# A vision layer with token selection, attention and a mixture of experts: image sums on TensorE, tanh written out, and another order of the first loads

## The chip, the cores and the metric

The kernel runs on one core of a Trainium2 chip. The metric is device time in microseconds for one execution.

## The reference, cut to what matters

`x` holds 16 images of 4 groups, 128 tokens (C) and 256 numbers (D). A selection weights the 4 groups of each image and adds them up; attention over the 128 tokens of an image with 16 heads and a relative position bias follows, then a mixture of 8 experts, of which each token takes two. Both have a layer norm ahead and a residual. The change concerns the selection:

```python
w = x.sum(axis=1).mean(axis=2)                    # per image: 128 numbers
h = gelu(w @ w1.T + b1)                           # 32 hidden, tanh form
w = softmax((h @ w2.T + b2).reshape(B, C, G).transpose(2, 0, 1), axis=0)
h = einsum('bgcd,gbc->bcd', x, w)
h = h + attention(layernorm(h))                   # scores + rel_emb[buckets]
h = h + experts(layernorm(h))                     # top 2 of 8, exact gelu
```

## The kernel before

All arithmetic is float32. Each engine has a program of its own, written out by hand; semaphores join them, so the order on an engine is the order of the code. Tokens lie on the 128 partitions. `xw2` holds the 16 images (a megabyte for two) and later takes the experts' second weights.

**Start.** SP issues the four attention weights (into `prob`, used as room) and images 0 to 3. TensorE makes the bias of all relative positions by a product (L706); ScalarE copies it out of PSUM into `rel_rows` (L529), writes it to `rel_dram`, and copies it back in four pieces (L535) of overlapping rows, 256 KB each, into `kbd`. SP issues images 4 to 15 once the rows are written. TensorE turns the weights (`psS`, `psP`; L715), DVE evacuates them, and when all four pieces are in, TensorE multiplies them by a mirrored identity (L728) and DVE keeps them as `relb`.

**Selection.** The images 0 to 3 are handled first, 4 to 15 together later. For 0 to 3 DVE sums each image (L1020) into `xsum`; for the others GpSimd folds four images at a time in halves down to 16 columns (`fold_images`, L446, six additions each) and DVE adds up the rest (L1239). Then come one product by `w1` (`select_hiddens`, L735), one activation of ScalarE (`Gelu_apprx_tanh`, L542), the product by `w2` (`select_logits`, L741) and a softmax over the groups (`select_weights`). `select_groups` adds the weighted groups of an image (L551, L1072) into `h_all`.

**Steps.** Image by image, a software pipeline of steps, one function `step(i, ...)` per engine: in step i the front works on image i (projection L773, scores L796, bias and row minimum on DVE L1094, exponentials on ScalarE), the back on image i-1 (transposes L806, values L816), the late part on image i-2, and `select_groups` and the first normalisation (`first_norm`, L1059, after `rstd`, a power taken on GpSimd, L404) on image i+1. `mask_keys` (L256) spreads the keys over the heads into `kbd`, in two halves. In steps 0 to 2 DVE does both; from step 3 on GpSimd does the second. The images 4 to 15 are selected between steps 1 and 3. After the steps the experts work through 39 tiles of 128 rows; the change leaves them as they are.

Of the kernel before, what the change touches and what calls it, by code (L numbers as in the profile page):

```python
# [17 lines left out]
ALU = mybir.AluOpType  # L18
ACT = mybir.ActivationFunctionType
AX = mybir.AxisListType  # L20

P = 128
# [23 lines left out]
FOLD = 16  # L46
# [15 lines left out]
def vit_layer_kernel(nc, x, tok_w1, tok_b1, tok_w2, tok_b2, Wq, Wk, Wv, Wo, rel_emb,  # L62
# [8 lines left out]
    with ExitStack() as ctx:  # L71
# [33 lines left out]
        tb1 = sb("tb1", [TOKH, 1])  # L105
# [44 lines left out]
        mirror = xn1[:, 0:P]  # L150

        w2T_tok = sel[0:TOKH, 0:G * P]
        w1T_tok = sel[:, 512:512 + TOKH]
        tl, te = sel[:, 576:576 + G * B], sel[:, 640:640 + G * B]
        xsum, tmx, tsm, trc = (sel[:, 704 + i * B:704 + (i + 1) * B] for i in range(4))
        tokh = sel[0:TOKH, 768:768 + B]
        padrecs = sel[:, 800:800 + LROWS * META]
        folded = sel[:, 1540:1540 + B * FOLD]
# [26 lines left out]
        small_in, relemb_in = sem("small_in"), sem("relemb_in")  # L185
        relrow_out = sem("relrow_out")
# [10 lines left out]
        setup_sb = sem("setup_sb")  # L197
        rel_ps = sem("rel_ps")
        rel_sb = sem("rel_sb")
        xsum_ok, xpart, xpart_ok = sem("xsum_ok"), sem("xpart"), sem("xpart_ok")  # L200
        tokh_ps, tokh_sb = sem("tokh_ps"), sem("tokh_sb")
# [27 lines left out]
        GATE_N = 9  # L229
        MASKS_AT, COUNTED_AT = 3, 8  # L230
# [42 lines left out]

        block = ctx.enter_context(nc.Block())
# [3 lines left out]
        def _(sp):  # L278
            for t, w in enumerate((Wq, Wk, Wv, Wo)):
                sp.dma_start(chunks(w_raw[t], DC, D), w.rearrange("(c p) i -> p c i", p=P)) \  # L280
                    .then_inc(small_in, 16)
            for b in range(B):
                if b == NG:
                    sp.wait_ge(relrow_out, 16)
                sp.dma_start(x_v[:, b], x[b].rearrange("g c d -> c g d")).then_inc(x_in[b // NG], 16)
# [78 lines left out]
        def _(pool):  # L364
# [6 lines left out]
            pool.wait_ge(gp_const, 6)  # L371
# [8 lines left out]
                .then_inc(gp_const, 1)  # L380
            pool.iota(pad_slot, pattern=[[1, LROWS]], base=0, channel_multiplier=LROWS) \
# [9 lines left out]
            pool.wait_ge(gp_const, 10)  # L391
# [26 lines left out]
            def step(i, front=True, late=True, nxt=True, batch=None, half=0):  # L418
# [3 lines left out]
                if front and later(i, 2):  # L422
                    mask_keys(pool, i, 1)
# [11 lines left out]
            fold_steps = [0]  # L435

            def fold_images(n):

                pool.wait_ge(x_in[n], 16 * NG)
                if n > 1:  # L440
                    pool.wait_ge(xpart_ok, n - 1)
                src, w = chunks(xw2[:, n * NG * G * D:(n + 1) * NG * G * D], NG, G * D), G * D // 2
                part_sums = chunks(fold, NG, w)
                while w >= FOLD:
                    dst = part_sums[:, :, 0:w] if w > FOLD else chunks(folded, B, FOLD)[:, n * NG:(n + 1) * NG]
                    i = pool.tensor_tensor(dst, src[:, :, 0:w], src[:, :, w:2 * w], ALU.add)  # L446
                    if w > FOLD:
                        i.then_inc(xpart, 1)
                        fold_steps[0] += 1
                        pool.wait_ge(xpart, fold_steps[0])  # L450
                        src = part_sums
                    w //= 2
                i.then_inc(xpart_ok, 1)

            fold_images(1)
            rstd_of(0, ln1, 3, ln1_pow)
            fold_images(2)
            step(0, late=False)
            fold_images(3)
            pool.wait_ge(xpart_ok, 3)  # L460
# [6 lines left out]
                               pattern=[[1, E], [-1, E]], channel_multiplier=0).then_inc(gp_late, 1)  # L467
            for i in range(1, NG + 2):
                step(i, late=i > 1)
# [45 lines left out]
        def _(act):  # L515
# [93 lines left out]
            def step(i, u, front=True, back=True, late=True, nxt=True, batch=None):  # L609
# [6 lines left out]
                if back:  # L616
                    pT_evac(i - 1, 0)
                    pT_evac(i - 1, 1)
                    exp(i - 1, 1 - u, 3)
# [762 lines left out]
```

## Time and profile before

| | us |
|---|---|
| median of 3 runs | 606.8 |
| lowest and highest | 606.23, 610.23 |
| the profiled execution, its own time | 608.99 |
| its span, first to last instruction | 606.4 |

The span contains 519.1 us in which TensorE is busy (86%), 271.6 of ScalarE, 249.7 of DVE and 223.6 of GpSimd. Engines are named as in the profile: PE is TensorE's matmul, PEld its weight load, DVE VectorE, ACT ScalarE, POOL GpSimd, SP the engine that issues most DMAs; a q behind a name is that engine's queue. A group "out<-in" names tiles, with L and a line of the kernel before. An execution is 2.6 us longer than its span.

### The profile page before, as it was taken

What the parts mean: (1) busy time and instruction counts of PE and PEld (TensorE: products, weight loads), DVE (VectorE), ACT (ScalarE), POOL (GpSimd) and SP (SyncE); (2) the same over time, 40 slices, a digit from 0 to 9 for tenths busy, and PEclk for the clock granted to TensorE, in tenths of its full rate; (3) what the DMA queues carried; (4) which work ended last, traced back from release to release, by engine and by line L of the source; (5) the groups of instructions that cost most, each with busy time, mean ns of one, the idle gap of its engine ahead of it and who ended that gap; (6) DMA issues with size and microseconds to landing.
All of it is one profiled execution on the core that took longest, in us unless ns stands there. A gap on an engine that the chain in (4) does not pass through costs nothing.

```text
span 606.4 us, 12723 instructions
## 1 busy us (share of the span) xinstructions
PE 519.1 (86%) x3490; PEld 422.9 (70%) x3491; DVE 249.7 (41%) x1076; ACT 271.6 (45%) x1003; POOL 223.6 (37%) x198
## 2 busy tenths in 40 slices
PE   2335898999988998897689999999999999999980
PEld 1113566666755665564589999999999999999970
DVE  1468766777766776664221231111111111111110
ACT  1011886887775877676324433333333333333310
POOL 2269302222354235435123346433333333333321
PEclk9667888999998999898699999999999999999995
DMA  7942000220203020305556656666666666666614
GB/s 247 319 156 70 2 18 23 84 88 19 89 19 88 17 87 18 89 18 153 189 175 176 177 171 174 175 179 181 185 185 189 191 182 174 177 174 174 177 24 147
DMA packets 50853, 78.51 MB, mean 129 GB/s; under 512 B 10384, under 2 KB 39328, under 8 KB 50624
## 3 DMA queue, kind: packets, MB, share of 16 engines
q1 hardware_dynamic: 39104, 66.28, 33.7%
q0 software_dynamic: 8592, 10.58, 10.3%
q10 hardware_dynamic: 3120, 1.23, 0.9%
q8 instruction: 15, 0.25, 0.2%
q14 instruction: 22, 0.18, 0.1%
HBM read 68.27 MB, written 11.90 MB: 132 GB/s over the span
## 4 chain that ended last, share of the span: by engine, by line
PE 49%; issue 25%; POOL 12%; DMA 5%; DVE 2%; ACT 1%; another core or an unknown queue 1%; ACTq 1%; SPq 0%; POOLq 0%; DVEq 0%
PE psVO L954 21%; PE psS L942 12%; PE psP L942 11%; POOL fold L446 5%; POOL kbd L256 3%; POOL rstd L404 2%; POOL meta_dram L413 2%; DMA xw<-in_x 2%; PE psQK L930 2%; DMA fold<-xn_dram,sel 1%; PE psQK L773 1%; ACT prob L590 1%; DMA rel_dram<-prob 1%; DVE prob L1094 1%
## 5 line engine op out<-in xcount | busy, mean ns | idle before, releaser
L954 PE MATMUL psVO<-xw,prob 128*128 x624 | 141.9, 380 | 0.8 <-DVE fold L1313 0.8
L954 PEld LDWEIGHTS psVO<-xw,prob 128*128 128x128 f32 x624 | 115.5, 190 | 15.9 <-issue 1.2
L491 POOL DMA_INDIRECT sum_dram<-fold,sel x39 | 62.1, 1592 | 166.7 <-DMA sel<-meta_dram 122.9
L590 ACT ACTIVATE prob<-prob,smin 128x128 f32<-128x128 f32 x256 | 99.5, 394 | 11.8 <-DVE smin L1094 10.4
L678 ACT ACTIVATE prob<-psS,b1T 128x128 f32<-128x128 f32 x160 | 45.6, 369 | 98.5 <-PE psS L942 93.5
L404 POOL TENSOR_TENSOR rstd<-ve,minus_half 128x1 f32<-128x1 f32 x32 | 29.8, 932 | 145.9 <-DVE ve L1055 145.9
L678 ACT ACTIVATE prob<-psP,b1T 128x128 f32<-128x128 f32 x152 | 43.3, 373 | 85.2 <-PE psP L942 81.4
L942 PEld LDWEIGHTS psS<-fold,w1c 128*128 128x128 f32 x640 | 76.8, 197 | 1.9 <-DVE fold L1308 1.0
L942 PE MATMUL psS<-fold,w1c 128*128 128x128 f32 x640 | 77.4, 281 | 0.6 <-DVE fold L1308 0.6
L796 PE MATMUL psS<-kbd,qkT 128*128 128x512 f32 x128 | 70.5, 636 | 5.9 <-DVE smin L1094 4.6
L942 PEld LDWEIGHTS psP<-fold,w1c 128*128 128x128 f32 x608 | 70.7, 192 | 3.0 <-DVE fold L1308 2.1
L942 PE MATMUL psP<-fold,w1c 128*128 128x128 f32 x608 | 71.1, 275 | 1.9 <-DVE fold L1308 1.9
L1094 DVE CUSTOM_DVE_ANT_0 prob<-psS,relb 128x128 f32<-128x128 f32 x256 | 58.5, 286 | 27.2 <-PE psS L796 21.8
L1313 DVE TENSOR_TENSOR fold<-psVO,relb 128x256 f32<-128x256 f32 x39 | 16.6, 425 | 121.8 <-PE psVO L954 121.8
L1308 DVE COPY fold<-psQK 128x256 f32<-128x256 f32 x39 | 16.5, 424 | 103.5 <-PE psQK L930 103.4
L579 ACT COPY pT<-psP 128x512 f32<-128x512 f32 x64 | 36.0, 588 | 29.6 <-PE psP L806 29.5
L590 ACT ACTIVATION_READ_ACCUMULATOR prob<-prob,smin 128x1 f32 x256 | 49.2, 192 | 0.0
L773 PE MATMUL psQK<-x1T,wT 128*128 128x128 f32 x256 | 39.3, 317 | 8.2 <-ACT x1T L559 7.4
L482 POOL DMA_INDIRECT fold<-xn_dram,sel x39 | 39.0, 1001 | 15.8 <-issue 12.0
L773 PEld LDWEIGHTS psQK<-x1T,wT 128*128 128x128 f32 x256 | 36.2, 225 | 10.9 <-ACT x1T L559 8.0
L806 PEld LDWEIGHTS psP<-ident,prob 128*128 128x128 f32 x256 | 31.7, 150 | 12.4 <-issue 11.5
L806 PE MATMUL psP<-ident,prob 128*128 128x128 f32 x256 | 39.7, 291 | 0.6 <-ACT prob L590 0.6
(161 smaller groups left out, 569.8 us busy)
## 6 DMA issues: line engine op xcount, KB each, us to landing
w1c<-in_L_ffn_W SPq DMA_DIRECT2D x39, 1024.0 KB
xw<-in_x SPq DMA_DIRECT2D x16, 512.0 KB, 9.5
xw<-in_L_ffn_W SPq DMA_DIRECT2D x8, 1024.0 KB
sum_dram<-h_all SPq DMA_DIRECT2D x17, 128.0 KB
xn_dram<-xn SPq DMA_DIRECT2D x16, 128.0 KB
out<-sum_dram SPq DMA_DIRECT2D x4, 512.0 KB, 5.7
kbd<-rel_dram ACTq DMA_DIRECT2D x4, 256.0 KB, 9.5
relb<-in_L_ffn_b SPq DMA_DIRECT2D x1, 1024.0 KB, 5.5
```

The source lines that it names most:

```text
L404: pool.tensor_tensor(rstd[i][:, :], ve[i][:, :], minus_half[:, :], ALU.pow) \
L482: pool.indirect_dma_start(out=xs[j % 2], out_offset=None, in_=xn_dram.ap()[0:EARLY_B * S if j < EARLY else N_TOK, :], in_offset=bass.Indir ...
L491: pool.indirect_dma_start(out=sum_dram.ap()[0:EARLY_B * S if j < EARLY else N_TOK + P, :], out_offset=bass.IndirectOffsetOnAxis(ap=row_no[ ...
L579: act.copy(pT[c % 2][:, :], psP[c % 2][:, :]).then_inc(pT_sb, 1)
L590: i = act.activation(blk, blk, ACT.Exp, bias=smin[:, k:k + 1], scale=-1.0, accum_out=ssum[:, k:k + 1])
L678: i = act.activation(hT[u][:, c * P:(c + 1) * P], hidden_ps[u][c // 4][:, c % 4 * P:(c % 4 + 1) * P], ACT.Gelu, bias=b1T[:, bass.ds(e * HC ...
L773: i = pe.matmul(psQK[:, (t * DC + oc) * S:(t * DC + oc + 1) * S], wT[t][:, ic * D + oc * P:ic * D + oc * P + P], x1T[:, ic * S:(ic + 1) * ...
L796: pe.matmul(psS[c % 2][:, :], qkT[:, w * S:(w + 1) * S], kbd[:, c * CH * S:(c + 1) * CH * S], start=True, stop=True).then_inc(s_ps, 1)
L806: i = pe.transpose(psP[c % 2][:, n * S:(n + 1) * S], pr[:, h * S:(h + 1) * S], ident[:, :])
L942: i = pe.matmul(hidden_ps[u][c // 4][:, c % 4 * P:(c % 4 + 1) * P], w1c[u][:, d * H + c * P:d * H + (c + 1) * P], xsT[:, d * P:(d + 1) * P ...
L954: i = pe.matmul(psVO[:, 0:D], hT[u][:, c * P:(c + 1) * P], xw2[:, bass.ds(e * (HC * D) + c * D, D)], start=(c == 0), stop=(c == HC - 1))
L1094: i = dve.tensor_tensor_reduce(prob[u % 2][:, h * S:(h + 1) * S], psS[c % 2][:, n * S:(n + 1) * S], relb[:, h * S:(h + 1) * S], 1.0, HIGHE ...
```

## The change

The three halves of the change are these. **Image sums:** the fold on GpSimd and both reductions on DVE are gone. TensorE multiplies the images themselves by `w1` and adds up groups and column halves in PSUM: `image_sums(n, k)` takes four images, each into its own block of 32 PSUM partitions, in 32 matmuls of 128 columns. DVE adds up the 128 columns (`hidden_start`), which now stand on partitions as 4 images x 32 hidden. `w2` is turned four times side by side (`tok_w2_wide`), and `z_wide` holds zeros for the images that a block does not belong to. **Activation:** gelu in its tanh form is written out: five small DVE operations, a tanh on ScalarE, two more on DVE. Exp and tanh come from one table load at the start. **Loads:** images 0 to 3 are issued ahead of the weights; the bias rows are copied by DVE; two of the four bias pieces are issued by SP and two by ScalarE; images 4 to 15 are issued when all four are in. Besides, ScalarE evacuates the weights, DVE's bias rows come after the first normalisation, and GpSimd masks the second half of the keys in steps 0 to 2 too.

SP's queue at the start, before:

```order
L280 DMA prob<-in_L_attn_Wq 128x2x256
L280 DMA prob<-in_L_attn_Wk 128x2x256
L280 DMA prob<-in_L_attn_Wv 128x2x256
L280 DMA prob<-in_L_attn_Wo 128x2x256
L285 DMA xw<-in_x 128x4x256 x16
```

And now:

```order
L289 DMA xw<-in_x 128x4x256 x4
L294 DMA prob<-in_L_attn_Wq 128x2x256
L294 DMA prob<-in_L_attn_Wk 128x2x256
L294 DMA prob<-in_L_attn_Wv 128x2x256
L294 DMA prob<-in_L_attn_Wo 128x2x256
L279 DMA kbd<-rel_dram 128x4x128 x2
L289 DMA xw<-in_x 128x4x256 x12
```

Four images moved to the head of the queue, and two bias pieces stand ahead of the other twelve. TensorE from its first product to the projection of image 0, before (`sel` holds the selection's small tiles, `fold` and `xn` the mirrored identity):

```order
L706 MATMUL psG<-prob 16x255
L715 MATMUL psS<-ident,prob 128x128 x8
L715 MATMUL psP<-ident,prob 128x128 x8
L718 MATMUL psQK<-ident,prob 128x32
L719 MATMUL psQK<-ident,prob 128x64
L721 MATMUL psVO<-ident,prob 32x128 x4
L728 MATMUL psS<-kbd,xn 128x512 x2
L728 MATMUL psP<-kbd,xn 128x512 x2
L735 MATMUL psG<-sel 32x4
L741 MATMUL psG<-sel 128x4 x4
L753 MATMUL psQK<-ident,xn 128x128 x2
L773 MATMUL psQK<-x1T,wT 128x128 x8
```

And now:

```order
L712 MATMUL psCX<-ident,prob 128x32
L715 MATMUL psVO<-ident,fold 128x128 x4
L726 MATMUL psG<-xw,sel 32x128 x32
L734 MATMUL psS<-ident,prob 128x128 x8
L742 MATMUL psG<-sel 128x4 x4
L734 MATMUL psP<-ident,prob 128x128 x8
L756 MATMUL psS<-kbd,fold 128x512 x2
L756 MATMUL psP<-kbd,fold 128x512 x2
L760 MATMUL psCX<-ident,prob 128x64
L770 MATMUL psQK<-ident,xn 128x128 x2
L790 MATMUL psQK<-x1T,wT 128x128 x8
```

The selection's products moved from behind the bias products (L728, now L756) to ahead of them. TensorE from the last scores of step 0 into step 1, before:

```order
L796 MATMUL psS<-kbd,qkT 128x512
L773 MATMUL psQK<-x1T,wT 128x128 x8
L806 MATMUL psP<-ident,prob 128x128 x8
L784 MATMUL psVO<-wT,x1T 128x256 x2
L816 MATMUL psCX<-pT,v_s 32x128 x4
```

And now:

```order
L813 MATMUL psS<-kbd,qkT 128x512
L726 MATMUL psG<-xw,sel 32x128 x32
L790 MATMUL psQK<-x1T,wT 128x128 x8
L823 MATMUL psP<-ident,prob 128x128 x8
L801 MATMUL psVO<-wT,x1T 128x256 x2
L726 MATMUL psG<-xw,sel 32x128 x32
L833 MATMUL psCX<-pT,v_s 32x128 x4
```

Two calls of the image sums (L726) stand there; a third stands between steps 1 and 2. The diff, cut to its core (the fold and the old functions that it removes are printed above):

```diff
+        mirror = fold[:, 1024:1024 + P]
+        tok_w2_wide = fold[:, 0:G * P]
...
+        Z_N = 7
+        ZCOL, TLCOL = P, 2 * P + 64
...
+        def load_mirror(eng, c):
+
+            eng.dma_start(chunks(rel_mirror[:, c * CH * S:(c + 1) * CH * S], CH, S),
+                          bass.AP(rel_dram, (c // 2 * HPC + c % 2) * (NREL + 1),
+                                  [(1, P), (2 * (NREL + 1), CH), (1, S)])).then_inc(rel_in, 16)
...
+            for b in range(NG):
+                load_x(b)
             for t, w in enumerate((Wq, Wk, Wv, Wo)):
...
+            sp.wait_ge(relrow_out, 16)
+            for c in range(NCH // 2, NCH):
+                load_mirror(sp, c)
+            sp.wait_ge(rel_in, 16 * NCH)
+            for b in range(NG, B):
+                load_x(b)
...
-                if front and later(i, 2):
+                if front:
                     mask_keys(pool, i, 1)
...
+            act.wait_ge(dv_const, 2)
+            act.activation(z_tanh[:, NG - 1:NG], minus_half[:, :], ACT.Exp)
+            act.wait_ge(rel_sb, 1)
+            act.dma_start(rel_dram.ap()[:, 0:NREL], rel_rows).then_inc(relrow_out, 16)
+            for n in range(NG):
+                act.dma_start(tb1[n * TOKH:(n + 1) * TOKH, :], tok_b1.unsqueeze(1)).then_inc(tokb_in, 16)
...
+            act.wait_ge(relrow_out, 16)
+            for c in range(NCH // 2):
+                load_mirror(act, c)
...
+            def wT_evac(t):
+                act.wait_ge(setup_ps, t + 3)
+                act.copy(wT[t][:, :], (psS + psP)[t][:, :]).then_inc(wT_sb, 1)
+
+            def select_tanh(n, k):
+
+                act.wait_ge(z_step, Z_N * n + 5)
+                act.activation(z_tanh[:, 0:k], z_in[:, 0:k], ACT.Tanh, scale=float(np.sqrt(2 / np.pi))) \
+                    .then_inc(z_act, 1)
...
-            select_hidden(0, 0, NG)
+            select_tanh(0, 1)
+            wT_evac(0)
+            wT_evac(1)
             select_exps(0, 0, NG)
+            wT_evac(2)
             first_group(0)
+            wT_evac(3)
             x1T_evac(0)
...
+            def image_sums(n, k):
+
+                pe.wait_ge(x_in[n], 16 * NG)
+                pe.wait_ge(tokw_sb, 2)
+                pe.wait_ge(rel_sb, 1)
+                for half in range(D // P):
+                    for g in range(G):
+                        for m in range(NG):
+                            i = pe.matmul(psG[m * TOKH:(m + 1) * TOKH, ZCOL + k * P:ZCOL + (k + 1) * P], w1T_tok[:, :],
+                                          x_v[:, n * NG + m, g, half * P:(half + 1) * P],
+                                          start=(half == 0 and g == 0), stop=(half == D // P - 1 and g == G - 1))
+                i.then_inc(z_ps, 1)
...
+                if sums:
+                    image_sums(2, 1)
...
             step(0, 0, back=False, late=False)
-            step(1, 1, late=False)
-            select_hiddens(1, NG, B)
-            pe.wait_ge(tokh_sb, 2)
+            image_sums(1, 0)
+            pe.wait_ge(b1T_sb, 1)
+            step(1, 1, late=False, sums=True)
+            image_sums(3, 2)
             step(2, 0)
...
+            dve.wait_ge(rel_ps, 1)
+            dve.tensor_copy(rel_rows, psG[0:HEADS, 0:NREL]).then_inc(rel_sb, 1)
...
+            def hidden_start(n, k):
+
+                dve.wait_ge(z_ps, 3 * n + 1)
+                at = Z_N * n
+                dve.tensor_reduce(z_sum[:, 0:k], chunks(psG[:, ZCOL:ZCOL + k * P], k, P), AX.X, ALU.add) \
+                    .then_inc(z_step, 1)
...
+            def hidden_end(n, k):
+
+                dve.wait_ge(z_act, n + 1)
...
+                dve.tensor_tensor(chunks(z_wide[:, 0:k * NG], k, NG), over(z_gelu[:, 0:k], NG),
+                                  under(own_image, k), ALU.mult).then_inc(z_step, 1)
...
-                    if not later(i, 2):
-                        mask_keys(dve, i, 1)
...
+            hidden_start(0, 1)
+            hidden_end(0, 1)
             select_weights(0, 0, NG)
             select_groups(0)
             first_norm(0)
+            bias_rows()
             step(0, 0, back=False, late=False)
             step(1, 1, late=False)
...
+            dve.wait_ge(z_ps, B // NG)
+            hidden_start(1, NG - 1)
+            step(2, 0, hidden=True)
```

## Rows read from the trace of the kernel before

**Rows 1.** Windows: us, busy us of PE, PEld, DVE, ACT, POOL, granted clock, DMA share, GB/s.

```profile
40.00:50.00 10.00, 4.14 (x18) 3.74 (x19) 7.56 (x5) 0.78 (x2) 9.54 (x6) 0.50 0.00 0
...
110.00:120.00 10.00, 9.29 (x72) 5.63 (x71) 7.21 (x34) 7.51 (x29) 3.91 (x3) 1.00 0.08 27
```

**Rows 2.** Waits from 0 to 46 us: total us, times, longest.

```profile
PE psQK L753 <- DVE xn L1059: 10.1, 1, 10.1
...
PE psS L728 <- DMA kbd<-rel_dram: 9.9, 1, 9.9
```

**Rows 3.** Order of time, 0 to 42 us: start, duration, instruction, idle before.

```profile
4.01 1.02 PE L706 MATMUL psG<-prob 32*16 32x255 f32 x2 [4.01 <-DMA prob<-in_L_attn_rel_emb]
...
8.24 0.33 ACTq L531 DMA_DIRECT2D rel_dram<-prob  x1
...
17.76 4.40 DVE L1020 TENSOR_REDUCE sel<-xw 128x4 f32<-128x4096 f32 x1
...
27.04 3.78 PE L728 MATMUL psS<-kbd,xn 128*128 128x512 f32 x4 [9.93 <-DMA kbd<-rel_dram]
...
33.64 0.23 PE L735 MATMUL psG<-sel 128*32 128x4 f32 x2
...
34.21 1.05 PE L741 MATMUL psG<-sel 32*128 32x4 f32 x8 [0.34 <-ACT sel L542]
...
40.71 4.48 POOL L446 TENSOR_TENSOR fold<-xw 128x2048 f32<-128x2048 f32 x1
40.84 4.51 DVE L1059 TENSOR_SCALAR xn<-h_all,mv,rstd 128x256 f32<-128x256 f32 x1 [0.77 <-POOL rstd L404]
```

**Rows 4.** DMA issues: queue, count, KB each, median us to landing.

```profile
prob<-in_L_ffn_b ACTq DMA_DIRECT2D x1, 32.0 KB, 7.0
...
tb<-in_L_tok_b ACTq DMA_DIRECT2D x1, 2.0 KB, 5.3
...
rel_dram<-prob ACTq DMA_DIRECT2D x1, 15.9 KB, 4.9
```

**Rows 5.** Windows of the loads, columns as in rows 1.

```profile
12.00:13.50 1.50, 0.87 (x4) 0.90 (x5) 0.00 (x0) 0.00 (x0) 0.00 (x0) 1.00 0.97 343
13.50:15.00 1.50, 1.50 (x9) 1.50 (x8) 1.09 (x2) 0.00 (x0) 0.00 (x0) 1.00 0.37 108
...
25.00:27.00 2.00, 0.00 (x0) 0.00 (x0) 0.00 (x0) 0.00 (x0) 1.20 (x1) 0.50 1.11 337
```

**Rows 6.** The normalisations (L1059): ns shortest/median/longest, first and last start us.

```profile
L1059 DVE TENSOR_SCALAR xn<-h_all,mv,rstd x32: 377/414/4589, 40.8 to 307.1; 128x256 f32<-128x256 f32 x32
```

**Rows 7.** Order of time, TensorE in steps 0 and 1.

```profile
45.40 0.69 PE L753 MATMUL psQK<-ident,xn 128*128 128x128 f32 x2 [10.14 <-DVE xn L1059]
...
46.55 3.74 PE L773 MATMUL psQK<-x1T,wT 128*128 128x128 f32 x16 [0.46 <-ACT x1T L559]
...
62.99 2.32 PE L773 MATMUL psQK<-x1T,wT 128*128 128x128 f32 x16
```

**Rows 8.** The four bias copies (tile kbd), issue to landing.

```profile
DMA to landing us min/median/max: 5.8/9.5/12.2
```

**Rows 9.** Order of time, TensorE at the start of step 2 and in it.

```profile
75.87 0.23 PE L735 MATMUL psG<-sel 128*32 128x12 f32 x2 [1.45 <-DVE sel L1239]
76.98 3.40 PE L773 MATMUL psQK<-x1T,wT 128*128 128x128 f32 x16 [0.88 <-ACT sel L542]
...
83.20 0.43 PE L816 MATMUL psCX<-pT,v_s 128*32 128x128 f32 x8
83.56 0.66 PE L806 MATMUL psP<-ident,prob 128*128 128x128 f32 x4
```

**Rows 10.** Order of time in step 3: both masks and the normalisation beside them.

```profile
98.39 1.23 DVE L256 TENSOR_TENSOR kbd<-qkT,hmask 128x1024 f32<-128x1024 f32 x1
...
99.99 1.89 POOL L256 TENSOR_TENSOR kbd<-qkT,hmask 128x1024 f32<-128x1024 f32 x1
...
101.17 0.87 DVE L1059 TENSOR_SCALAR xn<-h_all,mv,rstd 128x256 f32<-128x256 f32 x1
```

More of the change, by code:

```diff
@@ L45 @@
 LROWS = (E * REGION + P) // P
-FOLD = 16
 META = 4
@@ L467, in _ @@
                                pattern=[[1, E], [-1, E]], channel_multiplier=0).then_inc(gp_late, 1)
+            rstd_of(0, ln1, 3, ln1_pow)
+            step(0, late=False)
             for i in range(1, NG + 2):
@@ L607, in x2T_evac, with step @@
                 act.copy(x2T[:, :], psG[:, 0:DC * S]).then_inc(x2T_sb, 1)
-            def step(i, u, front=True, back=True, late=True, nxt=True, batch=None):
+            def step(i, u, front=True, back=True, late=True, nxt=True, batch=None, tanh=False):
                 if nxt:
@@ L647, in _ @@
             step(1, 1, late=False)
-            select_hidden(1, NG, B)
-            step(2, 0)
+            step(2, 0, tanh=True)
             select_exps(1, NG, B)
@@ L719, in _, with select_logits @@
[L719 to L723 removed]
+            def select_logits(n, a, b):
+                pe.wait_ge(z_step, Z_N * (n + 1))
+                pe.wait_ge(tokw_sb, 3)
+                for g in range(G):
+                    i = pe.matmul(psG[:, TLCOL + g * B + a:TLCOL + g * B + b], w2T_tok[:, g * P:(g + 1) * P],
+                                  z_wide[:, 0:b - a], start=True, stop=True)
+                i.then_inc(tl_ps, 1)
@@ L738, in select_logits @@
-            def select_logits(n, a, b):
-                pe.wait_ge(tokh_sb, n + 1)
-                for g in range(G):
-                    i = pe.matmul(psG[:, 288 + g * B + a:288 + g * B + b], w2T_tok[:, g * P:(g + 1) * P],
-                                  tokh[:, a:b], start=True, stop=True)
-                i.then_inc(tl_ps, 1)
+            pe.wait_ge(small_in, 16 * 3)
+            pe.wait_ge(tokw_sb, 2)
+            pe.transpose(psCX[:, 64:64 + E * HC], b1_raw, ident[0:E * HC, 0:E * HC]).then_inc(setup_ps, 1)
@@ L861, in ranks, with step @@
                           start=False, stop=True).then_inc(rank_ps, 1)
-            def step(i, u, front=True, back=True, late=True, nxt=True, batch=None):
+            def step(i, u, front=True, back=True, late=True, nxt=True, batch=None, sums=False):
                 if front:
@@ L1191, in rows, with step @@
                 dve.tensor_copy(pos[:, bass.ds(g * (NG * TOPK), NG * TOPK)], pos_f[:, :]).then_inc(pos_ok, 1)
-            def step(i, u, front=True, back=True, late=True, nxt=True, done=None, gate=None, place=None):
+            def step(i, u, front=True, back=True, late=True, nxt=True, done=None, gate=None, place=None, hidden=False):
                 if nxt:
```

171 lines of the change are left out of this document (72 added, 99 removed).

## The prediction

> **What bounds the kernel now.** I read the windows first, then the waits, then the instructions in order of time. In the windows the reader is to see that the first 60 us are not like the rest: from 40 to 50 us TensorE is busy for 4.14 us of 10, at a granted clock of 0.50 (1.2 GHz), and no DMA moves; from 110 to 120 us it is busy for 9.29 of 10 at 1.00 (2.4 GHz) [rows 1]. So the question is how early step 0 can start, and what steps 0 to 2 cost.
>
> In the waits up to 46 us, TensorE waits 9.9 us for the bias copies and then 10.1 us for the first normalised image [rows 2]. The order of time shows why [rows 3]. The bias rows are sent to memory at 8.24 us; with the 4.9 us that they take to land [rows 4] the copies back start at 13.1 us, yet TensorE's bias products begin at 27.04 us only. SP issues images 4 to 15 at the moment at which ScalarE issues the copies, and from 25 to 27 us the DMA engines still move 337 GB/s [rows 5]. DVE has the image sums ready at 17.76 + 4.40 = 22.2 us, but the product that wants them is queued on TensorE behind the bias products and runs at 33.64. Then 7.2 us of selection lead to the first normalisation at 40.84 us. It takes 4.51 us: it ends at 45.35, just after GpSimd's fold (40.71 + 4.48 = 45.19). The median of its 32 executions is 0.414 us, the longest 4.589 [rows 6]; that longest one is image 1's, beside the next fold. Step 0 begins with TensorE's transposes at 45.40 us [rows 7].
>
> **The change, part by part.** The sum is made against the profiled execution: 608.99 us, of which 606.4 is span and 2.6 lies around it. It is 2.2 us above the median of 606.8, to which the gain is applied at the end.
>
> *First loads.* Images 0 to 3 go ahead of the four weights on SP; the bytes are the same 3.4 MB. The engines move 343 GB/s up to 13.5 us and 108 after it [rows 5], so all of it has landed by about 13.5 us, and images 0 to 3, the first two thirds, by about 11 (an estimate from these two rows).
>
> *Bias copies.* The copy of the bias rows out of PSUM moves to DVE and no longer waits behind ScalarE's nine DMA issues and a table load. The product ends at 5.03 us [rows 3], so the write is issued at about 5.6 instead of 8.24 and the copies start at 10.5 us, two on ScalarE's queue and two on SP's, behind the rest of the first loads. Images 4 to 15 wait until all four have landed. From 13.5 us on, 1.05 MB at the 337 GB/s of rows 5 are 3.1 us; with some 2 us to land I take 19 us. The ends: one copy took 5.8 us at best and 12.2 at worst [rows 8], so 17 to 24 us.
>
> *Image sums on TensorE.* A call is 32 matmuls in column blocks, eight sets of four. The nearest row is the context product: four matmuls with the same 32-column blocks and 128 moving columns begin at 83.20 us, and TensorE's next group begins at 83.56 [rows 9], so 0.36 us a set. Eight sets are 2.9 us; bounds are 1.9 (sets that overlap by a third) and 5.8 (half the clock). The clock is 1.00 up to 15 us [rows 5]: the first call runs from 11 to 14 us.
>
> The Trainium skill (TensorEngine Tiling (Array Packing), Tiling Modes) counts four tiles in the 128x32 mode, and they execute in parallel. By it a set costs one full-width matmul: 2.32 / 8 = 0.29 us by the projection of rows 7, so 2.3 us a call, and the forecast would be 1 to 2 us lower.
>
> *Selection of images 0 to 3.* Seven operations of DVE on one column and a tanh replace a product and an activation. In rows 3 fifteen operations lie between 34.21 and 40.84 us, 0.44 us each with their waits and the large ones among them; these eight are small, and I take 1.8 us for them (3.5 at the most): 15.8 us. The eight transposes of Wq and Wk ahead of the logits take 2 x 0.66 us [rows 9] from 14 us, beside that. The logits to the first normalisation took 40.84 - 34.21 = 6.6 us: normalised at 22.4 + 0.4 = 22.8 us. The hidden layer's biases are DMAs issued by 8.4 us that take 5.3 to land [rows 4], in time.
>
> *Start of step 0.* The four bias products took 33.64 - 27.04 = 6.6 us at a clock of 0.50. From 19 us they end at 25.6, later than the selection; b1's transpose behind them waits for nothing, since its load, issued at about 12 us, takes 7.0 [rows 4]. Step 0 starts at 26.0 us instead of 45.40: **-19.4 us**. The ends are 24 (full clock) and 31 (latest copies).
>
> *Step 0.* The stalled normalisation gives back 4.589 - 0.414 = 4.2 us. TensorE comes straight from the bias products, so I take step 1's 2.32 us for the projection instead of 3.74 [rows 7]: 1.4. Against that, masking the second half of the keys moves from DVE to GpSimd in steps 0 to 2. Step 3 shows the price [rows 10]: GpSimd needs 1.89 us for what DVE does in 1.23, and DVE's normalisation beside it takes 0.87 and ends only after GpSimd has. In steps 0 and 1 the normalisation follows DVE's mask at once: 1.23 + 1.89 + 0.41 = 3.5 us where two masks and it are 2.46 + 0.41 = 2.9. That is +0.7 a step (bounds -1.2 and +1.9). Together **-4.9 us**.
>
> The Trainium skill (SBUF — State Buffer, Who interferes with whom) has this as a rule, and it speaks against the change: a VectorE operation with two SBUF inputs and a GpSimd operation that reads SBUF exclude each other, and the later one blocks until the first is done. Rows 10 agree, and whichever goes first the same 3.5 us comes out.
>
> *Image sums in steps 0 to 2.* Call 1 stands between steps 0 and 1 on TensorE, where x1T comes late from ScalarE: 2.0 of its 2.9 us, by my estimate. Call 2 stands inside step 1: 2.5. Call 3 takes the place of the old second product, around which TensorE stood still for 1.45 + 0.23 + 0.88 = 2.6 us [rows 9]: +0.3. Together **+4.8 us** (bounds 1 and 14). The images set no limit: 6.3 MB at 337 GB/s from 19 us are in by 40, and call 3 runs at about 50.
>
> *Rest.* Masking in step 1: +0.7. In step 2 two table loads of ScalarE are gone, and the projection that took 3.40 us [rows 9] may run nearer to 2.3, against seven small DVE operations and a tanh: **-0.6**. GpSimd's 18 folds cost nothing more, since what waited for them is counted. That ScalarE now evacuates the weights costs nothing: it has no other work until 33 us but DMA issues, which end by about 15.
>
> Sum: -19.4 - 4.9 + 4.8 + 0.7 - 0.6 = **-19.4 us**, which from 606.8 gives 587.4; I say **588 us**.
>
> **The rivals.**
> *The bias copies stay the bound.* If they need alone what they need now, 27.04 - 13.1 = 13.9 us, they land at 24.4, step 0 starts 5 us later, and the time is 593. For it: a copy moves pieces of 512 bytes whatever else runs. Against it: the engines moved 337 GB/s with copies and images mixed.
>
> *The column blocks do not overlap (slower).* If the 32 matmuls run one after the other at the projection's 0.29 us, a call takes 9.3 us, 6.4 more: step 0 starts 6.4 later and three more calls add 6.4 each, 588 + 25.6 = 614. It is slower than before from a call of 2.9 + 19 / 4 = 7.7 us on. Against it stands the 0.36 us for four.
>
> *The clock stays at half* through the start and steps 0 and 1: the projection gives nothing back and each of three calls costs 2.9 more, 588 + 1.4 + 8.7 = 598. For it: TensorE still has gaps before 19 us, and 0.50 held from 40 to 50 us.
>
> *The gain is given back later.* If something behind step 2 had a time of its own (the last images, the experts' weights), the end would not move: 606. Against it: no byte moves from 40 to 50 us, so no load is behind there.
>
> **How the numbers follow.** Forecast, 583 to 592: 0.66. Late copies: 0.15. Half clock: 0.11. Serial blocks: 0.03. Given back: 0.04, and 0.01 for the unforeseen, slower too. The range from 581 (copies at 17 us, full clock, 1.9 us a call) to 598 takes in the first three. 1% is 6 us, about what a measurement of this kernel can tell from no change. Faster by over 1%: 0.92; within 1%: 0.04; slower: 0.04.
>
> **What the profile after would show.** Bias products from about 19 us, image 0's transposes at about 26, calls of the image sums of about 3 us, the first two normalisations at 0.4 and 2.3 us, and the expert phase starting some 19 us earlier. The prediction is wrong if a call takes over 6 us, the copies land after 25 us, or steps 0 to 2 lose what the start gained.

## The result and the profile after

| | before, us | after, us |
|---|---|---|
| median, 10 runs each on one chip | 608.5 | 584.16 |
| lowest and highest | 605.29, 611.23 | 581.52, 586.37 |
| the profiled execution and its span | 608.99, 606.4 | 584.43, 582.7 |
| TensorE busy in the span | 519.1 | 520.6 |
| GpSimd busy in the span | 223.6 | 200.5 |

The ratio is 0.9602, with a 95% interval of 0.9574 to 0.9629: 24.3 us less, where 19.4 were forecast. TensorE is busy for as long as before, so on balance the gain is time in which it stood still: 87.3 us of the span before, 62.1 after.

Line numbers are now those of the kernel after: image sums L726, the weights' transposes L734, logits L742, bias products L756, transposes of the normalised image L770, projection L790, scores L813, normalisations L1105. Its order of time up to step 1 answers to [rows 3, 7, 9]. The trace records each of these products twice, so 32 matmuls are x64.

```profile
6.64 0.32 ACTq L520 DMA_DIRECT2D rel_dram<-prob  x1
10.24 2.82 PE L726 MATMUL psG<-xw,sel 128*32 128x128 f32 x64
11.98 0.92 SPq L279 DMA_DIRECT2D kbd<-rel_dram  x2
...
15.63 1.05 PE L742 MATMUL psG<-sel 128*128 128x4 f32 x8 [0.95 <-DVE sel L1061]
...
19.22 3.50 PE L756 MATMUL psS<-kbd,fold 128*128 128x512 f32 x4 [1.61 <-DMA kbd<-rel_dram]
...
22.17 0.41 DVE L1105 TENSOR_SCALAR xn<-h_all,mv,rstd 128x256 f32<-128x256 f32 x1 [0.70 <-POOL rstd L424]
22.56 1.88 PE L756 MATMUL psP<-kbd,fold 128*128 128x512 f32 x4
24.57 0.44 PE L770 MATMUL psQK<-ident,xn 128*128 128x128 f32 x2
25.47 2.05 PE L790 MATMUL psQK<-x1T,wT 128*128 128x128 f32 x16 [0.46 <-ACT x1T L556]
...
30.00 1.89 POOL L259 TENSOR_TENSOR kbd<-qkT,hmask 128x1024 f32<-128x1024 f32 x1
30.14 1.90 DVE L1105 TENSOR_SCALAR xn<-h_all,mv,rstd 128x256 f32<-128x256 f32 x1 [0.53 <-POOL rstd L424]
...
35.13 1.96 PE L726 MATMUL psG<-xw,sel 128*32 128x128 f32 x64
37.02 2.05 PE L790 MATMUL psQK<-x1T,wT 128*128 128x128 f32 x16
```

The reader is to see three things. The bias products begin at 19.22 us instead of 27.04. The selection is done beside them: the normalised image is there at 22.58 us, and nothing waits for it. The projection of image 1 follows at 37.02 us, where it stood at 62.99 [rows 7].

The wait of 10.1 us for the first normalised image [rows 2] has gone; TensorE's longest waits from 24 to 67 us are now these (us in total, times, longest):

```profile
PE psQK L779 <- DVE srcw L1153: 1.5, 1, 1.5
PE psS L813 <- DVE smin L1138: 1.4, 1, 1.4
PE psS L813 <- DVE kbd L259: 1.3, 1, 1.3
```

The windows answer to [rows 1, 5], with the same columns:

```profile
19.00:21.00 2.00, 1.78 (x2) 0.83 (x3) 1.75 (x4) 0.21 (x1) 0.00 (x0) 0.50 0.17 53
21.00:23.00 2.00, 2.00 (x5) 0.87 (x4) 1.16 (x4) 0.00 (x0) 0.58 (x1) 0.67 1.09 375
23.00:25.00 2.00, 2.00 (x7) 0.70 (x5) 1.91 (x4) 0.00 (x0) 0.00 (x0) 1.00 0.99 305
25.00:27.00 2.00, 1.54 (x14) 1.53 (x14) 1.37 (x5) 0.78 (x2) 0.00 (x0) 1.00 1.05 364
40.00:50.00 10.00, 10.00 (x144) 5.94 (x146) 6.85 (x33) 6.98 (x30) 3.22 (x2) 1.00 0.20 64
```

From 40 to 50 us TensorE is busy all the time at 2.4 GHz, where it had 4.14 us of 10 at 1.2. At 19 us it starts the bias products at 1.2 GHz and gets 2.4 in the middle of them. Images 4 to 15 are what moves at 305 to 375 GB/s from 21 us on, beside the products and step 0 rather than ahead of them.

Landmarks on TensorE (start, us) show where the 24 us come from:

| | before | after | difference |
|---|---|---|---|
| bias products | 27.04 | 19.22 | -7.8 |
| transposes of image 0 | 45.40 | 24.57 | -20.8 |
| projection of image 1 | 62.99 | 37.02 | -26.0 |
| of image 2 | 76.98 | 51.28 | -25.7 |
| of image 3 | 93.30 | 66.88 | -26.4 |
| of image 4 | 108.36 | 83.46 | -24.9 |
| end of the span | 606.4 | 582.7 | -23.7 |

The gain is complete at the projection of image 1; step 3 gives 1.5 us back, and the rest up to the end another 1.2, whose place no row here shows. Against the forecast of -19.4 the start brought 1.4 us more and steps 0 and 1 5.5; less these 2.7 and with 0.1 in step 2, that is the -23.7 of the span.

### The profile page after: what moved, and what is told of

It reads as the page before. It is cut to its first block, busy times and chain, and to the rows that moved or that the text cites. A ratio compares the mean times of both kernels' runs of the same rounds, so it can differ in the third digit from the quotient of the medians.

```text
span 582.7 us, 13228 instructions
## 1 busy us (share of the span) xinstructions
PE 520.6 (89%) x3742; PEld 424.8 (73%) x3743; DVE 235.5 (40%) x1083; ACT 268.1 (46%) x1003; POOL 200.5 (34%) x186
## 4 chain that ended last, share of the span: by engine, by line
PE 52%; issue 29%; POOL 9%; DVE 3%; DMA 2%; another core or an unknown queue 2%; ACT 2%; POOLq 0%; SPq 0%; DVEq 0%; ACTq 0%
PE psVO L972 22%; PE psS L960 12%; PE psP L960 11%; POOL kbd L259 4%; POOL rstd L424 2%; POOL meta_dram L433 2%; DMA fold<-xn_dram,sel 2%; PE psQK L948 2%; ACT prob L587 1%; PE psQK L790 1%; PE psP L823 1%; DVE prob L1138 1%; DMA sum_dram<-fold,sel 1%; PE psVO L844 1%
## 5 line engine op out<-in xcount | busy, mean ns | idle before, releaser
L587 ACT ACTIVATE prob<-prob,smin 128x128 f32<-128x128 f32 x256 | 99.5, 394 | 10.5 <-DVE smin L1138 7.6
L813 PE MATMUL psS<-kbd,qkT 128*128 128x512 f32 x128 | 69.5, 628 | 2.7 <-DVE smin L1138 1.4
L1359 DVE TENSOR_TENSOR fold<-psVO,relb 128x256 f32<-128x256 f32 x39 | 16.6, 425 | 121.9 <-PE psVO L972 121.9
L1354 DVE COPY fold<-psQK 128x256 f32<-128x256 f32 x39 | 16.6, 424 | 102.7 <-PE psQK L948 102.7
L790 PE MATMUL psQK<-x1T,wT 128*128 128x128 f32 x256 | 36.7, 302 | 7.6 <-ACT x1T L556 7.6
L790 PEld LDWEIGHTS psQK<-x1T,wT 128*128 128x128 f32 x256 | 33.2, 210 | 9.3 <-ACT x1T L556 7.2
```

What stands on the lines that cost most here:

```text
L587: i = act.activation(blk, blk, ACT.Exp, bias=smin[:, k:k + 1], scale=-1.0, accum_out=ssum[:, k:k + 1])
L790: i = pe.matmul(psQK[:, (t * DC + oc) * S:(t * DC + oc + 1) * S], wT[t][:, ic * D + oc * P:ic * D + oc * P + P], x1T[:, ic * S:(ic + 1) * ...
L813: pe.matmul(psS[c % 2][:, :], qkT[:, w * S:(w + 1) * S], kbd[:, c * CH * S:(c + 1) * CH * S], start=True, stop=True).then_inc(s_ps, 1)
```

## The experiments

All twelve ran in three sets, each beside the kernel before on one chip (medians 610.71, 610.0 and 608.7 us). A ratio is against the kernel before of its own set.

**The changed kernel again.** It ran unchanged in the first and third sets.

> The changed kernel once more, as the measure for the three others of this set. Every theory expects 584 us, a ratio of 0.960 to the kernel before, and image 0's transposes at 24.6 us.

> The changed kernel, as the measure for the three others of this set: a ratio of 0.959 to 0.960.

Measured: 586.29 us, 0.9586 [0.9557, 0.9616], and 582.4 us, 0.9579 [0.9556, 0.9601]. The ratio stands; what follows is held against it.

**Without the hold of images 4 to 15.**

```diff
-            sp.wait_ge(rel_in, 16 * NCH)
             for b in range(NG, B):
                 load_x(b)
```

> The changed kernel, but SP issues images 4 to 15 right behind its two bias copies and does not wait for all four copies. Theory (the copies were late because images shared the DMA engines): the last copy lands some 12 us after its issue at 12.0 us, as the slowest did in the kernel before, so the bias products start at about 24 us instead of 19.2, image 0's transposes at about 29.4, and the time is 4 to 5 us longer: 588 to 589 us. Rival (the pace of a copy is set by its pieces of 512 bytes, not by sharing): bias products still at 19 to 20 us and 584 us.

Measured: 588.96 us, 0.9649 [0.9621, 0.9678], 3.8 us more than the changed kernel of its set (0.0063 of 610.71; the two intervals leave 1.3 to 6.4, and the medians differ by 2.7). Of the four copies the slowest took 9.2 us, where it took 6.7 in the trace after. The order of time of this kernel:

```profile
21.90 3.78 PE L755 MATMUL psS<-kbd,fold 128*128 128x512 f32 x4 [2.77 <-DMA kbd<-rel_dram]
25.48 2.73 PE L755 MATMUL psP<-kbd,fold 128*128 128x512 f32 x4
28.34 0.44 PE L769 MATMUL psQK<-ident,xn 128*128 128x128 f32 x2
```

The products begin 3.3 us later than in the set's changed kernel (18.58) and take 6.3 us instead of 4.5, because the clock rises later in them (0.50 from 21 to 27 us). So the copies set the start of step 0, and the images delay them.

**Holding the images in the kernel before, and nothing else.**

```diff
-                    sp.wait_ge(relrow_out, 16)
+                    sp.wait_ge(rel_in, 16 * NCH)
```

> The kernel before with one line changed: images 4 to 15 are issued when all four bias copies have landed, not when the bias rows are written. Theory (the parts of the change need each other, since GpSimd's first power stands behind its first fold, and that waits for images 4 to 7): bias products at about 20 us instead of 27, but images 4 to 7 land at about 28 us, the fold ends at 38, the normalisation meets the next fold and step 0 starts at about 43.3 instead of 45.4 us: 2 us less, a ratio of 0.997. Rival (the late copies alone held up the start): step 0 starts at about 38 us, 7 us less, 0.988.

Measured: 609.62 us, 0.9987 [0.9967, 1.0008]: no difference, although the bias products begin at 18.95 us. The order of time of this kernel:

```profile
27.69 4.49 POOL L446 TENSOR_TENSOR fold<-xw 128x2048 f32<-128x2048 f32 x1 [22.04 <-DMA xw<-in_x]
32.26 5.20 POOL L446 TENSOR_TENSOR fold<-fold 128x1024 f32<-128x1024 f32 x4
...
37.81 0.58 POOL L404 TENSOR_TENSOR rstd<-ve,minus_half 128x1 f32<-128x1 f32 x1
38.37 4.48 POOL L446 TENSOR_TENSOR fold<-xw 128x2048 f32<-128x2048 f32 x1
38.50 4.51 DVE L1059 TENSOR_SCALAR xn<-h_all,mv,rstd 128x256 f32<-128x256 f32 x1 [1.06 <-POOL rstd L404]
...
43.07 0.69 PE L753 MATMUL psQK<-ident,xn 128*128 128x128 f32 x2 [17.17 <-DVE xn L1059]
```

The power for the first normalisation (`rstd`) stands on GpSimd's queue behind a whole fold, which now starts later since its images come later (27.69 us, where it was 25.80 in the kernel before); and the normalisation itself runs beside the next fold. TensorE waits 17.17 us. The wait for the copies became a wait for GpSimd. For the copies alone the hold is enough: with it the products begin 8.1 us earlier in this kernel; without it, but with everything else of the change, 5.1 us earlier (21.90).

**Without the folds, in the kernel before.** Five of the six additions of each fold are left out, so the sums of images 4 to 15 cover 32 of 1024 columns.

```diff
-                src, w = chunks(xw2[:, n * NG * G * D:(n + 1) * NG * G * D], NG, G * D), G * D // 2
-                part_sums = chunks(fold, NG, w)
+                src, w = chunks(xw2[:, n * NG * G * D:(n + 1) * NG * G * D], NG, G * D), FOLD
+                part_sums = chunks(fold, NG, G * D // 2)
```

> The kernel before, but GpSimd's folds are left out but for their last, smallest addition, so the sums of images 4 to 15 cover 32 of 1024 columns; loads, products and activations stay. Theory (GpSimd's folds hold up DVE's first two normalisations by 4.1 and 4.2 us): both take 0.41 us, step 0 starts at 41.3 instead of 45.4 and step 1 8 us earlier: 8 us less, 0.986. Rival (the stalls are hidden by other waits or given back by a slower clock): under 3 us, 0.995 to 1.

Measured: 600.86 us, 0.9848 [0.9823, 0.9873], 9.3 us less. The first two normalisations take 0.41 and 0.40 us instead of 4.51 and 4.59. Step 0 begins at 41.56 us.

**Both together, in the kernel before:** no folds, and the images held.

> Both of the last two edits in the kernel before: no folds (the sums of images 4 to 15 cover 32 of 1024 columns), and images 4 to 15 held until the bias copies have landed. Theory: bias products at about 20 us, first normalisation 13.8 us later as before, at 33.8, step 0 at 34.4 us, and the stall in step 0 gone as well: 15 us less, 0.975. What is then left to the changed kernel's 0.959, about 9 us, is the selection moved ahead of the bias products. Rival (the gain of the change lies in the selection alone): 8 us or less, as without the hold.

Measured: 591.34 us, 0.9694 [0.9661, 0.9727], 18.7 us less. The single effects (0.8 and 9.3) add up to 10.1, so nearly half of this exists only when both are there. The order of time of this kernel:

```profile
19.34 4.40 DVE L1020 TENSOR_REDUCE sel<-xw 128x4 f32<-128x4096 f32 x1
19.94 3.45 PE L728 MATMUL psS<-kbd,xn 128*128 128x512 f32 x4 [1.24 <-DMA kbd<-rel_dram]
...
32.24 0.41 DVE L1059 TENSOR_SCALAR xn<-h_all,mv,rstd 128x256 f32<-128x256 f32 x1 [0.77 <-POOL rstd L404]
32.70 0.69 PE L753 MATMUL psQK<-ident,xn 128*128 128x128 f32 x2 [6.05 <-DVE xn L1059]
```

TensorE still waits 6.05 us, for the selection that stands behind the bias products. In the changed kernel this wait is gone and step 0 begins 8.1 us earlier, at 24.57; the time is 5.6 us lower (24.3 against 18.7; the ratios come from two sets, and their intervals leave 3.0 to 8.2).

**The image sums without neighbours in different blocks.** The order of the loops is changed, so that eight matmuls of one image follow each other in the same block.

```diff
-                for half in range(D // P):
-                    for g in range(G):
-                        for m in range(NG):
+                for m in range(NG):
+                    for half in range(D // P):
+                        for g in range(G):
```

> The changed kernel, but the 32 matmuls of a call run image by image (eight in one column block, then eight in the next), so that neighbours share a block. Theory (a call is short because four blocks work side by side): 32 times 0.21 to 0.29 us are 6.8 to 9.3 us a call instead of 1.95; four calls, the first one partly hidden behind the bias copies, add 12 to 25 us: 0.98 to 1.00. Rival (the matmuls are short anyway, with or without the blocks): a call stays under 3 us and 0.96.

Measured: 599.08 us, 0.9839 [0.9798, 0.9881], some 14.5 us more than the changed kernel (0.0237 of 610.0, by the 0.9602 of the result). Its order of time:

```profile
27.52 0.44 PE L770 MATMUL psQK<-ident,xn 128*128 128x128 f32 x2 [1.39 <-DVE xn L1105]
...
39.17 5.95 PE L726 MATMUL psG<-xw,sel 128*32 128x128 f32 x64
45.05 2.05 PE L790 MATMUL psQK<-x1T,wT 128*128 128x128 f32 x16
...
61.43 5.95 PE L726 MATMUL psG<-xw,sel 128*32 128x128 f32 x64
67.32 2.05 PE L790 MATMUL psQK<-x1T,wT 128*128 128x128 f32 x16
```

A call takes 5.95 us instead of 1.95: 0.186 us for one matmul, where four in different blocks take 1.95 / 8 = 0.244 us. The blocks do overlap, by a factor of 3.05 for a whole call. The starts of the single records say more. Inside a block they come every 0.109 us, two to a matmul, so 0.218 us each; in the changed kernel four blocks start within 0.02 us of each other and the next four 0.109 us after them, so a set of four takes no longer than one matmul alone. The serial call gets below 32 x 0.218 us because neighbours overlap at its three changes of block. The rival, that neighbours in one block wait because they add to one place in PSUM, finds no support: the bias products, each with a place of its own, start their records every 0.43 us at full clock, which for 512 columns is 0.107 us per 128. Three calls cost 12 us more, and the start 2.3 to 4.4 (27.52 against 23.16 to 25.18 in the two repeats). The serial order would still have been a gain.

**Each of calls 1 to 3 twice**, which doubles the sums of images 4 to 15.

```diff
-                for half in range(D // P):
+                for half in list(range(D // P)) * (1 if n == 0 else 2):
```

> The changed kernel with every one of the 32 matmuls of calls 1 to 3 of the image sums done twice (the second pass starts over). Theory (what a call takes on TensorE stands in full on the path of steps 0 and 1, as the serial blocks suggest): three times 1.95 us, 5.9 us more, 0.969. Rival (calls fill time in which TensorE would wait anyway): call 3 and half of call 1 are hidden, 2 to 3 us more, 0.964.

Measured: 590.33 us, 0.972 [0.9693, 0.9746], 8.6 us more than the changed kernel of its set (0.0141 of 608.7). A call takes 3.70 us:

```profile
34.59 3.70 PE L726 MATMUL psG<-xw,sel 128*32 128x128 f32 x128
```

Step 0 is 2.5 us longer (from projection to projection, 14.1 against 11.55), of which 0.8 is a longer wait for DVE's mask, and step 1 is 3.5 longer: 1.75 for each of the three calls, as much as the eight added sets take (3.70 - 1.95). So what is added to a call is on the path with its whole length. The time shows 2.6 us more than the trace does; the two intervals together leave 6.5 to 10.7, so a remainder stays unexplained.

**DVE masks both halves of the keys in steps 0 to 2**, as before.

```diff
-                if front:
+                if front and later(i, 2):
                     mask_keys(pool, i, 1)
...
                     mask_keys(dve, i, 0)
+                    if not later(i, 2):
+                        mask_keys(dve, i, 1)
```

> The changed kernel, but DVE masks both halves of the keys in steps 0 to 2, as the kernel before did. Theory (GpSimd's mask holds up DVE's normalisation, 1.90 us instead of 0.41 in steps 0 and 1): the second normalisation takes 0.4 us and ends at about 31.2 us instead of 32.04, so step 1 starts some 0.9 us earlier; in step 1 scores come late anyway, so 0 to 0.9 more; 582.5 to 583.3 us. Rival (the stall is hidden behind the scores, or DVE's added 1.2 us in step 2 costs as much): 584 us, no difference.

Measured: 586.8 us, 0.9586 [0.955, 0.9622]: no difference. Step 0 is shorter, from a projection at 25.89 to the next at 36.50 us: 10.6 against 11.55 in the changed kernel, and the second normalisation takes 0.41 us. Step 2 is longer, 17.6 against 15.6 us. In its order of time TensorE waits for `srcw`, which stands behind the longer mask on DVE's queue, and then runs at half the clock:

```profile
60.16 0.53 PE L779 MATMUL psQK<-ident,srcw 128*128 128x128 f32 x2 [1.95 <-DVE srcw L1153]
...
61.21 2.07 PE L813 MATMUL psS<-kbd,qkT 128*128 128x512 f32 x2
```

The price that was forecast for step 0 is there (0.9 us against 0.7). Of the 2.0 us that step 2 is longer, 0.5 come from the longer wait (1.95 us against 1.47), and 1.5 are lost behind it at half the clock, in this one execution.

**The table's gelu instead of the written-out one**, in the changed kernel, without the four small operations of DVE that wrote it out.

```diff
-                act.wait_ge(z_step, Z_N * n + 5)
-                act.activation(z_tanh[:, 0:k], z_in[:, 0:k], ACT.Tanh, scale=float(np.sqrt(2 / np.pi))) \
+                act.wait_ge(z_step, Z_N * n + 2)
+                act.activation(z_gelu[:, 0:k], z[:, 0:k], ACT.Gelu_apprx_tanh) \
...
```

> The changed kernel, but gelu is ScalarE's function again (two DVE operations ahead, one behind, instead of five and two), so that its table and that of exp are loaded in turn, 1.28 us each, twice. Theory (the start is bound by the bias copies, so the selection has about 2 us to spare there; in step 2 the two loads stand in ScalarE's row of exponentials): start as before the edit, step 2 longer by 0.5 to 2.5 us, 584.5 to 586.5 us. Rival (the loads are hidden, and the DVE operations that are saved, 1 us each time, count): 583 to 584 us.

Measured: 585.34 us, 0.9593 [0.9555, 0.9631]: no difference. Four loads of a table are there again, in ScalarE's order of time:

```profile
15.37 1.28 ACT L539 ACT_TABLE_LOAD   x1 [11.15 <-issue]
17.85 1.28 ACT L544 ACT_TABLE_LOAD   x1
...
57.43 1.28 ACT L539 ACT_TABLE_LOAD   x1
61.45 1.28 ACT L587 ACT_TABLE_LOAD   x1
```

The first two delay the first normalised image to 23.96 + 0.41 = 24.37 us, and the bias products end at 24.31: for the start of step 0 the cover was just long enough. But DVE, which goes on from that normalisation to the bias rows and then to the mask, is 1.0 us later with the mask, and TensorE waits 2.36 us for it where it waited 1.28:

```profile
30.62 1.98 PE L813 MATMUL psS<-kbd,qkT 128*128 128x512 f32 x4 [2.36 <-DVE kbd L259]
```

So step 0 takes 12.6 us instead of 11.55, while step 2 takes 15.0 and is not longer than in the changed kernel (15.6). The trace has a price of the table's gelu, then, about 1 us in step 0, which is under what the time can tell.

**Calls 1 and 2 earlier:** call 1 inside step 0, call 2 between steps 0 and 1, and DVE masking both halves in step 0.

```diff
...
-            step(0, 0, back=False, late=False)
-            image_sums(1, 0)
+            step(0, 0, back=False, late=False, sums=(1, 0))
+            image_sums(2, 1)
...
-            step(1, 1, late=False, sums=True)
+            step(1, 1, late=False)
...
```

> The changed kernel with the calls one place earlier: call 1 inside step 0 behind the projection of the values, where TensorE waits 1.3 us for the keys, call 2 between steps 0 and 1, none inside step 1; and in step 0 DVE masks both halves of the keys again. Theory (call 1 hides there, step 1 loses a call from its path, step 0 the stalled normalisation): step 1 starts 0.9 to 1.3 us earlier and step 2 a further 1 to 1.9, in all 2 to 3 us less, 0.955. Rival (step 1 is bound by DVE and ScalarE, so that a call inside it costs nothing): 0.9 to 1.3 us less, 0.957 to 0.958, inside the uncertainty.

Measured: 583.88 us, 0.9596 [0.9564, 0.9627]: no gain over the changed kernel. In its order of time call 1 waits for its images:

```profile
29.48 1.96 PE L726 MATMUL psG<-xw,sel 128*32 128x128 f32 x64 [2.62 <-DMA xw<-in_x]
31.37 1.98 PE L813 MATMUL psS<-kbd,qkT 128*128 128x512 f32 x4
```

Step 0 is 2.3 us longer for it (13.8) and step 1 only 1.1 shorter, since TensorE then waits 0.39 us for `srcw` from DVE: taken out of step 1, a call gives back less than its length. By the trace both theories missed (the time alone would not exclude the rival's), since neither had asked when images 4 to 7 land: at 29.5 us, which is what holding them costs.

**The same, with ten transposes of the identity** ahead of the bias products, so that TensorE comes to them busy.

```diff
+            for r in range(10):
+                pe.transpose(psCX[:, 256 + r % 2 * P:256 + (r % 2 + 1) * P], ident[:, :], ident[:, :])
             pe.wait_ge(rel_in, 16 * NCH)
```

> The last kernel with ten transposes of the identity, whose result nobody reads, on TensorE between the last weight and the bias products, where it waits about 1.6 us. Theory (the bias products run at 1.2 GHz because TensorE stood still ahead of them): the four take 3.7 us instead of 5.1 and step 0 starts about 1.4 us earlier. Rival (the clock there is set by the gaps earlier on, and ten transposes don't lift it): the same 5 us, and up to 0.7 us lost since the transposes end after the copies have landed.

Measured: 582.9 us, 0.958 [0.955, 0.961]. The products ran at 2.4 GHz from the start and took 3.7 us, but they did so without the transposes too, in the kernel above. The same products took 5.2, 4.5 and 5.1 us in three executions of the changed kernel. So this run tells nothing, and whether such a fill is worth anything stays open. No version is measurably ahead of the changed kernel.

## Why the prediction was right, and where it missed

The time of 584 lies in the range of 581 to 598, and the mechanism is the one that was named: step 0 starts earlier, and the two stalled normalisations shrink, from 4.51 and 4.59 us to 0.41 and 1.90. That the number came within 4 us of 588 is in part luck: up to step 2 the gain was 7.0 us larger than the sum, and 2.7 us lost from step 3 on, for which the sum had no term, brought a part of it back.

*Bias copies.* They were forecast to land at 19 us and did so at 19.2, by two errors that cancel: they were issued at 11.98 us instead of 10.5, since the rows' write was issued at 6.64 instead of 5.6, and the slowest then took 6.7 us where the sum left it 8.5. The hold is worth 3.8 us (the run without it); the rival of late copies, 5 us, would be this one if the hold did nothing.

*Bias products.* 6.6 us were taken from the trace before; they took 5.2, since the clock rose to 2.4 GHz within them. The start of step 0 thus came at 24.57 us instead of 26.0, 1.4 us of what the sum fell short by.

*Selection.* Forecast normalised at 22.8 us, done at 22.58, and covered by the products as the text said. That cover keeps the start of step 0 where it is under the table's gelu too (24.44 us).

*Step 0.* With call 1 it was forecast to be 2.9 us shorter (-4.9 + 2.0) and is 5.1: from transposes to the next projection 17.59 us before and 12.45 after. The two normalisations were to take 0.4 and 2.3 us; they took 0.41 and 1.90, the second beside GpSimd's mask of 1.89. With the mask on DVE it took 0.41. The Trainium skill (SBUF — State Buffer, Who interferes with whom) gives VectorE and GpSimd a shared pair of ports under an exclusive lock, and names `tensor_scalar`, the normalisation's operation, among those that can take the pair, in a mode that uses two ports. Its clause on two SBUF inputs, on which the prediction drew, speaks of operations like the masks, while the normalisation reads one tile of that size. The durations agree with such a lock: 4.51 us beside a fold of 4.48, and 1.90 beside a mask of 1.89. Which of the two clauses is at work in the normalisation, no run here shows. What the text did not have is what came behind the stalled normalisation. TensorE stood still for 4.59 us there, and then ran the last scores of step 0 at half its clock, as the order of time of the kernel before shows:

```profile
59.02 2.04 PE L796 MATMUL psS<-kbd,qkT 128*128 128x512 f32 x2 [4.59 <-DVE smin L1094]
60.86 0.63 PE L753 MATMUL psQK<-ident,xn 128*128 128x128 f32 x2
61.29 1.92 PE L796 MATMUL psS<-kbd,qkT 128*128 128x512 f32 x2
```

Its windows from 59 to 63 us have a granted clock of 0.50:

```profile
59.00:61.00 2.00, 1.98 (x3) 0.86 (x4) 0.72 (x8) 2.00 (x11) 1.92 (x2) 0.50 0.00 0
61.00:63.00 2.00, 2.00 (x6) 0.91 (x5) 0.93 (x8) 2.00 (x10) 1.84 (x3) 0.50 0.00 0
```

These three groups took 62.99 - 59.02 = 3.97 us before and 35.13 - 33.03 = 2.10 after: a stall of 4.59 us cost 1.9 more than its own length (1.4 in the kernel with the images held, behind a stall of the same 4.59 us).

*Image sums.* **This is the term that missed.** A call was put at 2.9 us, from a set of four context products at 0.36 us [rows 9]. A set takes 0.244 us by the length of a call, which is 1.95. The share of a call on the path was put at 2.0 of 2.9 us for call 1 and 2.5 for call 2, and call 3 at +0.3; the doubled calls show that what is added to a call is on the path with its whole length, and the earlier calls that one taken out of step 1 gives back 1.1 us. Call 2 costs 1.77 us (40.74 to the next product at 42.51), and around call 3 it is 48.44 to 51.28, 2.84 us, where 73.40 to 76.98 were 3.58: -0.7. Step 1 with both was to be 3.5 us longer and is 0.3 longer (13.99 and 14.26). The row chosen for the price held a wait at its seam: four products after which another group starts 0.36 us later are not four that follow their like (the eight sets that were added to a call took 1.75 / 8 = 0.22 us each). The Trainium skill (TensorEngine Tiling (Array Packing), Tiling Modes) says that different tiles can execute in parallel, and has four of them in this mode. By this the prediction put a call at 2.3 us, nearer to 1.95 than the row was, and in the changed kernel the eight sets take as long as the eight full-width matmuls of the projection (1.95 and 2.05 us). The serial order at 5.95 us agrees.

The first call came out as forecast, 2.82 us against 2.9, but by luck: the sum took it at full clock from [rows 5], and its matmuls took 423 ns up to 11.9 us and 272 after.

Steps 0 and 1 together fell 5.5 us below the forecast. Of these, 1.9 are the half clock behind the stall, 1.8 calls 2 and 3, 0.7 the mask's price in step 1 (which is 14.27 us long with either engine masking), and 0.6 two projections of 2.05 us where 2.32 was taken; 0.5 stay in smaller terms.

*Rest.* Step 2 was to be 0.6 us shorter and is 0.7, as the difference of two larger terms: the projection and the transposes behind it take 1.6 us less (4.40 and 2.76 us), and TensorE's wait for `srcw` is 1.1 longer (0.35 and 1.47).

*The rivals.* Serial blocks would have given 599, not 614: a matmul of the serial call takes 0.186 us on average, where the projection's 0.29 was taken for it. Half the clock through steps 0 and 1 did not come: the granted clock is 1.00 from 23 to 70 us, and TensorE's longest wait in these steps is 1.4 us. "Given back later" holds in part: in the profiled execution step 3 takes 16.6 us where it took 15.1, as its order of time shows.

```profile
76.97 0.69 PE L779 MATMUL psQK<-ident,srcw 128*128 128x128 f32 x2 [2.09 <-DVE srcw L1153]
...
78.18 2.08 PE L813 MATMUL psS<-kbd,qkT 128*128 128x512 f32 x2
```

TensorE waits 2.09 us for `srcw` from DVE, where it waited 0.92 before, and the scores behind it run at half the clock (2.08 us where they take 1.12). In both repeats the wait is there with 2.08 us but not the half clock, and step 3 takes 15.15 us. That is no longer than before only because step 3 then began at half the clock (projection and transposes 2.72 and 1.91 us, where they take 2.05 and 1.04). So a longer wait took that loss's place, and the clock behind it costs 1.4 us more in the profiled execution.

**What made the gain.** The landmark is the start of step 0 and the time against the kernel before, from rows of the runs above:

| | step 0, us | time, us |
|---|---|---|
| before | 45.40 | |
| images held | 43.07 | -0.8 |
| no folds | 41.56 | -9.3 |
| both | 32.70 | -18.7 |
| the whole change | 24.57 | -24.3 |

So 18.7 of the 24.3 us are there once the folds' work is off GpSimd and the images are held, nearly half of it by the two together alone. The remaining 5.6 us are what the rest of the change brings, net of three calls of 1.95 us that take over the folds' work. In the traces its main part is the selection's place ahead of the bias products, as step 0 starts 8.1 us earlier; no run took that place away alone. The written-out activation and the moved mask are worth nothing here that the time can tell.

## What to carry to other kernels

Where taking one wait away lengthens another, both have to go together: the held images alone gave 0.8 us and the missing folds 9.3, but both gave 18.7. Before an engine is made busy with long instructions, look at what stands behind them on its queue: with the images held, TensorE waited 17.17 us for a normalisation whose power of 0.6 us stood behind a fold, and 6.05 us when the folds were gone. And take an instruction's price from a place where it follows its own kind, since a seam to another group can hold a wait; and count with a stall of TensorE the clock that what follows it may lose.

## What the runs showed of the hardware that was not expected

The column of the granted clock reads 1.00 in the first 15 us of both kernels, but TensorE's work there has at first the durations of half the clock: a matmul of the first call of the image sums takes 423 ns up to 11.9 us and 272 after, as in the other calls (2.82 us a call against 1.95). In the kernel before, eight transposes of the weights take 1.94 us at 12.63 us, where eight take 1.04 in step 1. Up to 15 us, durations tell more than that column.

Four float32 matmuls of 128 columns in four column blocks take as long as one alone, 0.218 us, if neighbours lie in different blocks. The order of three loops decides it: image by image, a call took 4.0 us more.

The clock at the bias products differs between executions of one kernel: they took 5.2, 4.5 and 5.1 us with the same code, and 3.7 in three kernels that differ only later or only by a filling. A microsecond of the start is thus not decided by the code.
